# A graph network's count matrix: free banks reported to TensorE by GpSimd, clears in pairs, one heavy cell a lane

### What does this kernel compute?

```python
# L0: mean over incoming edges        L3: three graph convolutions
out = segment_sum((h[src] @ W + b), dst) / clip(deg, 1)
h = relu(x @ W_in.T + b_in)
for l in range(3):                      # norm = dinv[row] * dinv[col], with self loops
    h = h + relu(segment_sum(norm * (h @ gcn_W[l].T)[row], col) + gcn_b[l])
```

### Which lines change?

GpSimd takes over the waits for free banks and passes them to TensorE, one gate for four parts; ScalarE clears two banks with one activation, after every second panel. A lane has one heavy cell: the cell of its middle key, with as many edges as the lane has keys equal to it; the columns of these cells are made by VectorE at the end of the sort, and GpSimd stores them ahead of its first gate. So the matrix has 50 blocks of rows, in 5 chunks of 10 (20 matmuls to a pair), and the mean layer's rows have a second weight column for what bf16 cuts off the weight. `after` moves the product with the weights, and in panel 0 the turn too, to later chunks.

```diff
-HALF = GK // 2
+GATE = 4
-HEAVY = 1024
-HV = SN // HEAVY
+MIDDLE = SN // 2
+HV = 1
-NC = 3
+NC = 5
                 def take_heavy(v, cur):
-                    link(v, v.tensor_tensor(same, first, last, ALU.is_equal))
-                    for k in range(HV):
-                        step(v, v.tensor_scalar(runs[:, k, :], runs[:, k, :], other[:, k:k + 1], same[:, k:k + 1],
-                                                ALU.mult, ALU.add))
+                    link(v, v.tensor_scalar(same, keys[cur], run_f[:, 1, :], None, ALU.is_equal, ALU.add, accum_out=count))
+                    step(v, v.tensor_tensor(keys[cur], keys[cur], same, ALU.max))
+                    sorted_in.append((sorted_step.n, cur))
...
+                    for k in range(NK):
+                        cols = PANEL_COLS[k]
+                        last = v.tensor_scalar(heavy_cell[:, 2 * k * WD:2 * k * WD + cols], target[:, 0:cols],
+                                               float(2 * k * WD), heavy_to[:, 0:1], ALU.add, ALU.is_equal)
+                    last.then_inc(heavy_cells.sem, 1)
                     def hots(q, turn, r):
                         for n in range(GK // HK):
-                            if n * HK % HALF == 0:
-                                empty = v.value_load(part_panel[:, dyn(q * GK + n * HK + HALF - 1, 1)], min_val=1,
-                                                     max_val=PANELS + 1)
-                                past(v, block_mm, (q - HB) * GK + n * HK + HALF)
-                                v.sem_inc(passed_v.sem, 1)
-                                v.wait_ge(emptied.sem, empty)
+                            past(v, block_mm, (q - HB) * GK + (n + 1) * HK)
                         for j in range(GK):
                             if j % HK == 0:
                                 past(pe, ends_hot, q * (GK // HK) + j // HK + 1)
+                            if j % GATE == 0:
+                                past(pe, bank_free, q * (GK // GATE) + j // GATE + 1)
-                            if k > 0 or later:
+                            if (place * NK + k) % 2 == 0 and (k > 0 or later):
+                                old = (place * NK + k - 2) % BANKS * 2 * WD
                                 a.wait_ge(panel_kept.sem, i * NK + k)
-                                a.activation(ps_b[:, old:old + 2 * WD], none, ACT.Copy).then_inc(emptied.sem, 1)
+                                a.activation(ps_b[:, old:old + 4 * WD], none, ACT.Copy).then_inc(emptied.sem, 2)
                 @block.gpsimd
                 def _(g):
-                        for n in range(HV):
-                            last = g.tensor_scalar(heavy_cell[:, k, n, 0:PANEL_COLS[k]], target[:, 0:PANEL_COLS[k]],
-                                                   heavy_to[:, n:n + 1], float(-2 * WD * k), ALU.subtract, ALU.is_equal)
+                    def free(q, turn, r):
+                        for j in range(GATE - 1, GK, GATE):
+                            panel = g.value_load(part_panel[:, dyn(q * GK + j, 1)], min_val=1, max_val=PANELS + 1)
+                            g.wait_ge(emptied.sem, panel)
+                            g.sem_inc(bank_free.sem, 1)
+                    turns(g, [(free, 0)], Q2, HB)
                     g.wait_ge(heavy_out.sem, 16 * NK)
-                    link(v.tensor_scalar(dinv[:, b], counts, 1.0, None, ALU.add))
+                    link(v.reduce_sum(edges[:, 0:n], ps[:, 2 * pair:2 * pair + n, 3 * D:3 * D + 2], AX.X))
+                    link(v.tensor_scalar(dinv[:, b], edges[:, 0:n], 1.0, None, ALU.add))
-                        need = (0, 0, split + 1) if layer == 0 else (split - NK + 5, split - NK + 9, split + 1)
+                        need = (0,) * (NC - 1) + (split + 1,)
+                        if layer:
+                            need = tuple(split - NK + 1 + (CB * (c + 1) - 1) // 4 for c in range(NC - 1)) + (split + 1,)
-                            turn_at, weigh_at = ((0, 0), (0, 1)) if not isinstance(k, int) or k < NK - 1 else ((0, 0), (1, 0))
+                            turn_at, weigh_at = ((0, 0), (1, 0))
+                            if isinstance(k, int) and k == 0:
+                                turn_at, weigh_at = ((1, 0), (2, 0))
```

More of the change, by code:

```diff
@@ L624, in graph_kernel @@
             panel_end = accT[64:65, 0:PANELS].bitcast(I32)
+            heavy_cell = ends_k[:, :, :].rearrange("p a b -> p (a b)").bitcast(F16)
+            target = tmp("target", [P, 2 * WD], F16)
             lanes = tmp("lanes", [P, TP // 2, ENDS, 2], BF16)
@@ L693, in _ @@
                     g.iota(lane_no[:, :], [[0, 1]], base=0, channel_multiplier=1).then_inc(made.sem, 1)
+                    g.iota(target[:, :], [[1, 2 * WD]], base=0, channel_multiplier=0,
+                           allow_small_or_imprecise_dtypes=True).then_inc(made.sem, 1)
                     g.iota(iota_h[:, :, :], [[1, P], [0, 2]], base=0, channel_multiplier=0,
@@ L699, in _ @@
                            allow_small_or_imprecise_dtypes=True).then_inc(made.sem, 1)
-                    g.wait_ge(made.sem, m0 + 5)
+                    g.wait_ge(made.sem, m0 + 6)
                     g.affine_select(out=before2[:, :], in_=before2[:, :], compare_op=ALU.is_gt, fill=0.0,
@@ L912, in take_heavy @@
                 def take_heavy(v, cur):
[L914 to L918, removed]
-                    link(v, v.tensor_tensor(same, first, last, ALU.is_equal))
+                    middle, bits = keys[cur][:, MIDDLE:MIDDLE + 1], keys_i[cur][:, MIDDLE:MIDDLE + 1]
+                    same, count = keys[1 - cur], run_f[:, 2, :]
+                    real = run_f[:, 0, :]
+                    step(v, v.tensor_copy(run_f[:, 1, :], middle))
+                    step(v, v.tensor_scalar(real, middle, 1.0, None, ALU.is_lt))
                     step(v, v.tensor_scalar(run_i[:, 0, :], bits, 13, (NB_BITS - 1) * P, ALU.logical_shift_right,
@@ L1183, in _ @@
                 def _(g):
[L1184 to L1187, removed]
-                        for n in range(HV):
-                            last = g.tensor_scalar(heavy_cell[:, k, n, 0:PANEL_COLS[k]], target[:, 0:PANEL_COLS[k]],
-                                                   heavy_to[:, n:n + 1], float(-2 * WD * k), ALU.subtract, ALU.is_equal)
-                        last.then_inc(heavy_cells.sem, 1)
                     for k in range(NK):
                         cols = PANEL_COLS[k]
-                        g.wait_ge(heavy_cells.sem, k + 1)
-                        g.dma_start(adj_h[k * P:(k + 1) * P, NB * cols:SB * cols].rearrange("p (n c) -> p n c", n=HV),
-                                    heavy_cell[:, k, :, 0:cols]).then_inc(heavy_out.sem, 16)
+                        g.wait_ge(heavy_cells.sem, 1)
+                        g.dma_start(adj_h[k * P:(k + 1) * P, NB * cols:SB * cols],
+                                    heavy_cell[:, 2 * k * WD:2 * k * WD + cols]).then_inc(heavy_out.sem, 16)
+                    def free(q, turn, r):
[4 more added lines that the diff above has]
+                    turns(g, [(free, 0)], Q2, HB)
                     g.wait_ge(heavy_out.sem, 16 * NK)
@@ L1282, in keep_turned, with norm_relu @@
                          ACT.Copy).then_inc(turned_kept.sem, 1)
-        def norm_relu(table, turned_to=None, ones=(), clear=True, squares=None, centred_already=False):
+        def norm_relu(table, turned_to=None, ones=(), zeroed=None, clear=True, squares=None, centred_already=False):
             with ExitStack() as ctx:
@@ L1309, in _ @@
                         g.memset(t, 1.0).then_inc(made.sem, 1)
+                    if zeroed is not None:
+                        g.memset(zeroed, 0.0).then_inc(made.sem, 1)
                     if clear and ones:
@@ L1313, in _ @@
                         g.memset(accT[:, :], 0.0).then_inc(made.sem, 1)
-                made.n += len(ones) + (1 if clear else 0)
+                made.n += len(ones) + (1 if clear else 0) + (0 if zeroed is None else 1)
                 if table:
@@ L1422, in mean_layer @@
                 with nc.sbuf_tensor("mean_rest", [P, 2, GB, D], F32) as rest:
-                    norm_relu(False, rowsT, ones=[rowsT[D:D + 1, :], nodes[:, 0:NB, 3 * D:3 * D + 1]], clear=False,
+                    norm_relu(False, rowsT, ones=[rowsT[D:D + 1, :], nodes[:, 0:NB, 3 * D:3 * D + 1]],
+                              zeroed=nodes[:, 0:NB, 3 * D + 1:3 * D + 2], clear=False,
                               squares=spare)
@@ L1491, in _ @@
                 def _(pe):
-                    multiply_panels(pe, ring, nodes, 3 * D + 1, ps, 0, (0, 0, 1), lambda k, c, pair: None)
+                    multiply_panels(pe, ring, nodes, 3 * D + 2, ps, 0, (0,) * (NC - 1) + (1,), lambda k, c, pair: None)
                 @block.vector
@@ L1504, in _ @@
                             wait_pair(v, 0, k, pair)
-                            counts = ps[:, 2 * pair:2 * pair + n, 3 * D]
-                            link(v.tensor_scalar(dinv[:, b], counts, 1.0, None, ALU.add))
```

(6 more changed lines are left out.)

22 lines of the change are left out of this document (9 added, 13 removed).

### What did one profiled run look like?

How to read it: one execution, slowest core, us unless ns; L and a number is a source line. 1 busy time by engine, 2 the same in 40 slices (tenths; PEclk the granted TensorE clock), 3 DMA queues, 4 the chain that set the end, 5 groups by cost and what they waited for, 6 DMA issues and landing times. The chain is left out here.

```text
span 8684.5 us, 135899 instructions
## 1 busy us (share of the span) xinstructions
PE 5822.4 (67%) x29812; PEld 4117.1 (47%) x29813; DVE 4301.2 (50%) x14700; ACT 1758.3 (20%) x3520; POOL 3273.6 (38%) x3354
## 2 busy tenths in 40 slices
PE   4313666794555554555454778888878888889999
PEld 4312443573333333333332455555555555677877
DVE  7877777424666666666666233333333333432222
ACT  0013888202111111111112111111111111110000
POOL 0105000004555555555552555555555555300000
PEclk9856777897777777777777566556665656689999
DMA  1231332553333333333332222222222222256666
GB/s 31 102 100 61 107 103 100 187 221 75 71 72 70 71 69 71 71 70 71 71 69 31 43 34 34 35 34 35 35 34 34 35 35 35 23 207 246 255 240 232
DMA packets 1052581, 764.66 MB, mean 88 GB/s; under 512 B 868977, under 2 KB 978241, under 8 KB 1032914
## 3 DMA queue, kind: packets, MB, share of 16 engines
q1 hardware_dynamic: 664738, 483.03, 18.4%
q0 software_dynamic: 131808, 243.11, 11.8%
q10 hardware_dynamic: 255904, 37.09, 2.5%
HBM read 657.77 MB, written 143.22 MB: 92 GB/s over the span
## 5 line engine op out<-in xcount | busy, mean ns | idle before, releaser
L1874 POOL DMA_INDIRECT rows<-node_rows,idx_ring x1612 | 1528.9, 948 | 1201.8 <-DMA idx_ring<-src_all 707.7
L1874 POOL DMA_INDIRECT rows<-node_rows_wide,idx_ring x1612 | 1545.9, 959 | 1099.9 <-DMA idx_ring<-sorted_pairs 574.3
L1923 PE MATMUL ps_sum<-hots,act_ring 128*97 128x128 f32 x3224 | 647.2, 365 | 1281.2 <-DVE hots L1908 530.2
L1911 DVE TENSOR_SCALAR hots<-iota,lane_all 128x128 f32<-128x128 f32 x1612 | 462.9, 288 | 1807.3 <-remote 1250.0
L1923 PEld LDWEIGHTS ps_sum<-hots,act_ring 128*97 128x97 f32 x3224 | 545.9, 230 | 1579.0 <-DVE accT L1917 1107.3
L1923 PE MATMUL ps_sum<-hots,msg 128*96 128x128 f32 x3224 | 722.6, 399 | 397.6 <-DVE hots L1911 194.1
L1386 PE MATMUL ps_conv<-conv_rows,adj_ring 128*128 128x288 bf16 x7497 | 942.5, 288 | 44.3 <-DVE conv_rows L1345 22.0
L1917 DVE TENSOR_TENSOR accT<-accT,ps_sum 97x128 f32 (+1 forms) x3224 | 908.3, 282 | 49.3 <-issue 16.7
L1386 PEld LDWEIGHTS ps_conv<-conv_rows,adj_ring 128*128 128x128 f16 x7497 | 738.3, 99 | 233.3 <-issue 23.1
L2031 PEld LDWEIGHTS ps_w<-w2w,hid 97*128 97x128 f32 x3224 | 581.8, 271 | 530.8 <-issue 475.5
L1950 PE MATMUL ps_e<-w1e,aT 128*128 128x384 f32 x1612 | 817.9, 644 | 18.0 <-DVE aT L1986 15.5
(11 more groups left out here) (341 smaller groups left out, 6088.8 us busy)
## 6 DMA issues: line engine op xcount, KB each, us to landing
adj_ring<-adjacency SPq DMA_DIRECT2D x144, 2176.0 KB, 7.8
adjacency<-panels SPq DMA_DIRECT2D x588, 128.0 KB, 1.7
idx_ring<-sorted_pairs SPq DMA_DIRECT2D x1612, 1.0 KB
attr_ring<-sorted_attr ACTq DMA_DIRECT2D x1612, 16.0 KB
rows<-node_rows_wide,idx_ring POOLq DMA_INDIRECT x1612
attr_ring<-sorted_attr SPq DMA_DIRECT2D x1612, 8.5 KB
rows<-node_rows,idx_ring POOLq DMA_INDIRECT x1612
sorted_attr<-in_edge_attr SPq DMA_DIRECT2D x5, 5000.0 KB
```

What stands on the lines that cost most here:

```text
L1874: g.indirect_dma_start(out=rows[:, r, j, 0:width], out_offset=None, in_=table, in_offset=bass.IndirectOffsetOnAxis(ap=idx, axis=0)).then_i ...
L1911: last = v.tensor_scalar(hots[:, r % 2, j, :], iota[:, :], lane, None, ALU.is_equal)
L1923: last = pe.matmul(ps_sum[0:M, r % 2, j, :], what(r, j), hots[:, r % 2, j, :], start=True, stop=True)
```

### What were the times without the change?

| | us |
|---|---|
| three runs: lowest, median, highest | 8740.71, 8757.48, 8760.54 |
| profiled execution: its own time, its span | 8686.3, 8684.5 |
| mean granted TensorE clock | 0.739 of full speed |
| busy: TensorE matmuls, VectorE, GpSimd, ScalarE | 5822.4, 4301.2, 3273.6, 1758.3 |

### What did the forecast say?

It took ScalarE with its own register loads to bound the counting loop before, TensorE's stream after; +2 - 41 - 5 - 18 + 29 - 12 = -45 us off the 8757.5 median gave 8712 us, range 8655 to 8775.

### Did it help?

Run time went down by 0.69%.

The changed kernel takes 8689.92 us at the median (8668.28 to 8712.22), the kernel before 8757.48: a ratio of 0.9931 with a 95% interval of 0.9901 to 0.996, so 35 to 87 us less. The profiled execution took 8702.86 us (span 8701.0), more than before's profiled one.

| | before | after | change | predicted |
|---|---|---|---|---|
| keys stored (end of the sort) | | | +2.9 | +2 |
| block "adjacency" starts, to first weight load | 3.29 | 7.00 | +3.7 | +4.8 |
| count: first weight load to last matmul | 781.1 | 746.1 | -35.0 | -46 |
| mean layer, first to last matmul | 313.0 | 306.0 | -7.0 | -5 |
| graph layers, first to last matmul | 1008.1 | 995.2 | -12.9 | -1 |

What follows compares the result with a forecast made beforehand.

Steps and rivals of the forecast that it cites:

- end of the sort: End of the sort: two passes over 2048 keys, at most 2.4 us each, replace two half-lane passes: +2 us (0 to +3).
- mean layer: Mean layer: 49 of 2499 matmuls go, -6 us, and one more column gives +1: -5 us.
- TensorE's own stream at 4.2 us a turn: Counting loop: TensorE's instruction stream with four waits a turn of 16 matmuls sets it, 175 turns, 735 us (718 to 788).
- 14.1 to 15.3: Counting loop: ScalarE's time a block in us after the change, down from 15.8, bounding the loop at 690 to 750 us.
- up to 0.4 us off each of three holes: Counting loop: ScalarE's holes at register loads for panels 0, 4 and 8 shrink, its sequencer running some three activations ahead.
- The turn in the layers: Graph layers: TensorE waits for VectorE's update, 0.8 us in 33 full panels, 1.0 more in three one-block panels: +29 us.
- Between layers: Between graph layers: TensorE's waits for first chunk and heavy rows shrink by 6 us a boundary: -12 us (-6 to -20).
- The start: Counting loop's start: 7.3 us of GpSimd stores and one gate make TensorE begin at 782.1, not 777.3; loop ends at 1517.
- about 6: Between graph layers, a sign of being right: the wait for heavy rows falls to about 6 us, from 10.62.
- the 20 us that were named as a sign of being wrong: Graph layers: their getting 20 us shorter was named as a sign that the forecast is wrong.
- TensorE waiting for GpSimd's signal: Counting loop: named, with turns over 4.4 us, as a sign that the forecast is wrong.
- The slower rival: Counting loop: GpSimd's loads wait for VectorE, 1.74 us a gate, 700 gates 1218 us, +441, about 9195 us; chance 0.10.

Runs made afterwards that it cites:

- run 1: Changed kernel with ScalarE clearing one bank after every panel again, gates on GpSimd kept: counting loop 773.2 us, against 746.1 in the changed kernel.
- run 3: Changed kernel with one GpSimd gate for eight parts instead of four: counting loop 743.4 us, against 746.1 in the changed kernel.
- run 4: Changed kernel with each pair of banks cleared right behind the copy of its second bank, not one panel later: counting loop 859.2 us, against 746.1.
- run 5: Changed kernel with ScalarE's range checks on panel ends replaced by one register operation each: counting loop 712.7 us, against 746.1 in the changed kernel.
- run 6: Kernel before with only ScalarE's 13 range checks a block replaced by one register operation each: counting loop 715.5 us, against 781.1.
- run 2: Kernel before with only the paired clears put in, VectorE still waiting for banks: counting loop 778.6 us, against 781.1.
- run 9: Changed kernel, layers' turn one chunk later, ScalarE's range checks replaced, heavy-column stores moved from GpSimd to SyncE: 8578.38 us, ratio 0.9844 to the kernel before.
- run 7: Changed kernel with GpSimd loading and checking each gate's number twice: counting loop 960.7 us, against 746.1 in the changed kernel.

### Why was the prediction right, and where it was not?

The total was right, and the sum of the stages nearly (-48 for -45), but partly by luck: the counting loop with its start gave 10 us less than forecast and the graph layers 12 more, and some 20 us of the median's -67.6 lie in no stage that the forecast had.

- **What bounds the loop after the change: the step that failed.** The prediction had TensorE's own stream at 4.2 us a turn and put ScalarE beside it. A turn took 4.28 us, but ScalarE was the bound (runs 1, 3, 4, 5): 15.2 us a block, at the upper end of its 14.1 to 15.3. TensorE's own stream is at most 4.09 us a turn, which is what a turn took with the four waits kept and ScalarE's checks gone (run 5). The reading of the kernel before, ScalarE with its own register loads, was right as far as run 6 shows (66 us for its range checks), and was given up one step too early; that VectorE's waits for banks don't count there beside it was too much said (run 2).
- **Why ScalarE's holes didn't shrink.** The term "up to 0.4 us off each of three holes" assumed a sequencer three activations ahead. The clear's wait for the copy before it stands on the sequencer as an instruction of its own (line 1176): in the timeline above it passes at 1106.65, when the copy of 1106.02 has ended, and only behind it do the steps of the load begin (1106.73). The Trainium skill (Perfetto Trace Analysis, Per-engine timelines) says that a sequencer-only instruction holds the sequencer while it waits, and an activation's own wait is taken in a queue behind it; the trace agrees, with these times. In the changed kernel half the holes have such a clear right ahead of them. There the loads of panels 4 and 8 start 0.16 us (median) before that clear does, where it was 0.76 us in the kernel before, with a clear between the two copies; these 72 holes are 1.29 us long on average. The other 74, with a copy right ahead, are 0.48, and all 146 before were 0.95. What one half gained the other nearly lost: 128 us of these holes for 139, 0.07 us off each (155.2 for 159.1 in the views, which count all idle time before copies). Run 4 shows what a later wait costs.
- **The turn in the layers.** The stall was there, in every panel as predicted, but 0.42 to 0.56 us instead of 0.8. The term added the weight loader's idle time (0.93 us) to a matmul's start; the matmuls' own idle time at that place was 0.65. The one-block panels got 1.0 us more, as predicted.
- **Between layers** -14.6 for -12, **mean layer** -7.0 for -5, **end of the sort** +2.9 for +2: the two passes over the keys took 2.35 and 2.29 us, and from the last merge to the store it is +1.9; the other 1.0 lies ahead of that.
- **The start.** The first weight load came at 783.83, of which 2.9 us are the sort's; of the 7.3 us of stores, 3.7 counted (run 9).
- **The signs named.** The loop ended at 1529.9, not 1517. That no tile waits for a clear and that a clear takes 1.036 us were right. The heavy-row waits of 4.3 and 8.1 us fit "about 6" on average, but are 3.0 to 6.5 in the five other profiles with these layers, by which the layers also come near the 20 us that were named as a sign of being wrong. "TensorE waiting for GpSimd's signal" was named as a sign that the forecast is wrong; it came, and for the loop it was wrong: the signal is late because GpSimd itself waits for clears (177 us).
- **The slower rival** didn't come about, though its rule, 700 times a gate, held where run 7 made gates the bound: a gate took 0.82 us, and GpSimd's load of a number 0.288 us at the median while VectorE made tiles of 1.756:

```profile
L1194 POOLq TENSOR_LOAD <-accT x700: 282/288/653, 782.6 to 1527.7; - x175
```

The Trainium skill (SBUF — State Buffer, Who interferes with whom) has a VectorE instruction with two SBUF inputs contend with a GpSimd instruction that reads SBUF. A register load isn't held that way here: 454 of the 700 lay wholly within one of these tiles, with the same median of 0.288 us.

### To carry to other kernels

Where an engine's idle time lies behind its own register loads, look at what those loads are made of before anything is moved between engines: one register operation in place of a range check, on 13 numbers a block, gave the kernel before 66 us, more than the whole change gave in that loop. A releaser named in a view is the last event, not the cause: take the suspected engine's time away (run 5) or add to it (run 4), and see whether the loop follows. Two edits that bring 8 and 2.5 us apart can bring 35 us together, so undo them one at a time and put them in one at a time.

### What did the runs show of the hardware?

- A range check after a register load costs ScalarE's sequencer 0.22 us a number (147 and 18 ns and gaps), as much as a quarter of the load of four numbers (0.92 us).
- Waiting on the sequencer for the copy just ahead, instead of the one before it, cost ScalarE 0.22 us a pair of banks (run 4), and behind a clear its loads then began 0.09 to 0.12 us after the clear's start.
- A wide clear is worth it only in the engine's own time: 1.036 us for 1024 columns against 0.608 for 512 (run 1). Since activations overlap, that is 0.07 us a pair by their starts (0.95 against twice 0.51), and 27 us of loop between run 1 and the change, where the pairs also shift the register loads.
- A second load of the same number on GpSimd, with its check, took 0.55 us, where a whole gate (address, load, check, wait, signal) takes 0.82.
